# Offset conv of seven images a matmul with the bounding beside it, nested far rows, and rotated shifted copies

**Profiler page.** The page is one execution under the profiler, slowest core; times in us unless marked ns, Lnnn a source line. Parts: engine busy times, 40 slices in busy tenths (PEclk is TensorE's granted clock), DMA queues, the critical chain, the costliest instruction groups (busy, mean ns, idle before and its releaser), DMA issues. The chain is left out here.

```text
span 4581.2 us, 80559 instructions
## 1 busy us (share of the span) xinstructions
PE 3673.3 (80%) x31993; PEld 1530.3 (33%) x31993; DVE 3305.6 (72%) x4227; ACT 1333.8 (29%) x2243; POOL 1655.3 (36%) x1023
## 2 busy tenths in 40 slices
PE   4989898989898989999999999999999764253113
PEld 2434343333333333333333333333333221121000
DVE  3959595959595969696868686878686713988644
ACT  1323232222222222323232223232323213254128
POOL 2626261616161626252525353534342104132000
PEclk9999999999999999999999999999999865677555
DMA  2020202020202020202020202121212144000119
GB/s 52 23 52 22 52 21 53 21 52 21 52 22 52 23 52 22 54 20 54 20 54 20 54 21 54 26 50 27 43 18 41 27 91 122 7 21 14 42 44 374
DMA packets 102741, 216.51 MB, mean 47 GB/s; under 512 B 46488, under 2 KB 83864, under 8 KB 94712
## 3 DMA queue, kind: packets, MB, share of 16 engines
q1 hardware_dynamic: 88600, 172.04, 14.3%
q10 hardware_dynamic: 13728, 38.97, 5.5%
HBM read 72.61 MB, written 60.87 MB: 29 GB/s over the span
## 5 line engine op out<-in xcount | busy, mean ns | idle before, releaser
L1046 DVE TENSOR_TENSOR prods<-pb,windows 128x896 f32<-128x896 f32 x1792 | 1834.7, 1082 | 124.7 <-PE pb L1281 115.6
L1303 PE MATMUL po<-prods,w 64*64 64x448 f32 x14784 | 1749.5, 543 | 12.1 <-ACT taken L776 7.4
L1281 PE MATMUL pb<-parts,sel_p 64*64 64x448 bf16 x7168 | 794.3, 370 | 59.4 <-DVE prods L1046 55.9
L1303 PEld LDWEIGHTS po<-prods,w 64*64 64x64 f32 x14784 | 643.3, 134 | 334.6 <-issue 143.8
L640 POOL TENSOR_SCALAR x_bin<-x_in,bin_s,bin_t 64x784 bf16<-64x784 f32 x240 | 715.9, 2983 | 46.6 <-issue 46.6
L1281 PEld LDWEIGHTS pb<-parts,sel_p 64*64 64x64 bf16 x7168 | 233.8, 106 | 877.9 <-DVE prods L1046 711.8
L776 ACT ACTIVATE taken<-po 64x448 f32<-64x448 f32 x224 | 120.7, 539 | 1065.8 <-PE po L1303 1064.5
L1376 PE MATMUL po<-prods,wdyn 128*64 128x448 f32 x1792 | 353.8, 545 | 13.5 <-DVE x_cur L991 6.9
L649 POOL TENSOR_TENSOR rest<-hat 64x448 f32<-64x448 f32 x112 | 127.4, 1138 | 530.7 <-ACT hat L735 530.7
L1223 PE MATMUL po<-x_bin,w 128*64 128x448 bf16 x2880 | 308.6, 374 | 0.0
L619 POOL TENSOR_TENSOR rstd<-var_eps,neg_half 128x1 f32<-128x1 f32 (+1 forms) x49 | 29.3, 599 | 763.7 <-DVE var_eps L907 761.1
(11 more groups left out here) (178 smaller groups left out, 4114.3 us busy)
## 6 DMA issues: line engine op xcount, KB each, us to landing
x_in<-in_x SPq DMA_DIRECT2D x112, 224.0 KB, 2.8
x_scratch<-x_cur SPq DMA_DIRECT2D x16, 1568.0 KB, 5.1
out<-y SPq DMA_DIRECT2D x16, 1568.0 KB, 18.4
front<-x_scratch SPq DMA_DIRECT2D x12, 1568.0 KB, 13.7
prods<-windows ACTq DMA_DIRECT2D x128, 97.5 KB, 6.2
prods<-windows SPq DMA_DIRECT2D x128, 97.5 KB, 6.7
im<-map_scratch SPq DMA_DIRECT2D x72, 101.4 KB
parts<-high SPq DMA_DIRECT2D x448, 14.0 KB, 1.8
```

The source lines that it names most:

```text
L1046: v.tensor_tensor(duo_slots(c, t).rearrange("p h (r c) -> p h r c", c=W), pb2[(i * BC + c * NDUO + t) % 2][:, :, 0:CH] .rearrange("p h (r ...
L1281: last = mm(bank(i, n, place(t, half))[s * C:(s + 1) * C, :], sel_p[rows_of, 8 * s + t % 8, :], parts[number % 2][rows_of, t // 8, :], sta ...
L1303: last = mm(po[s != half][half * C:(half + 1) * C, 0:CH], w1[rows_of, k, :], at_q, start=q == half, stop=q == NGROUPS - 1)
```

**Timings so far.**

| what | value |
|---|---|
| median of 3 runs | 4578.16 us (4573.12 to 4582.35) |
| the profiled execution's own time | 4582.93 us |
| its span in the trace | 4581.2 us |
| PE busy | 3673.3 us (80%) |
| DVE (VectorE) busy | 3305.6 us (72%) |
| ACT (ScalarE) busy | 1333.8 us (29%) |
| POOL (GpSimd) busy | 1655.3 us (36%) |
| mean DMA rate | 47 GB/s |

**Reference program.**

```python
avgmap = jnp.mean(x, axis=1, keepdims=True)
maxmap = jnp.max(x, axis=1, keepdims=True)
catmap = jnp.concatenate([maxmap, avgmap], axis=1)
off = conv3x3(catmap, w_off) + b_off                # 18 channels: dy, dx of 9 taps
py = ys + ki - 1 + dy;  px = xs + kj - 1 + dx
vals = _bilinear_gather(catmap, py, px)             # zero outside the image
conv = jnp.einsum('bckhw,ock->bohw', vals, w_def.reshape(1, 2, 9)) + b_def
w = sigmoid(batch_norm(conv))                       # over all images and positions
return x * w
```

**Patch.** The offset conv takes seven images in a matmul (126 partitions in and out) in five groups, the last of which overlaps the one before; all five groups have input buffers of their own, and eight PSUM banks are used. VectorE bounds the offsets in this stage, against positions loaded into `low`, instead of GpSimd in `sampling`. The image is zeroed, and the map strips are zeroed and loaded, in this stage too. In `sampling` the far rows are nested conditions that end at the first row out of the range, and a loop is left for what lies further; `far_columns` is the same for columns. The second image's shifted copies of f are issued from the fifth on, round. In `apply_gate` two factor buffers and one x buffer lie in the space of `image`. The constants for the weights of seven images follow from `QN`.

```diff
@@ -173,7 +173,7 @@
 TB = 2 * W
 NTB = HW // TB
 MW = W + 2
-QN = 4
+QN = 7
 OFFC = 18
 WX, WY = 4, 6
 TWICE = 3
@@ -213,11 +213,14 @@
         norm3 = kept("norm3", [P, PAIRS, 2])
         ident = kept("ident", [P, P])
         blocks_one_to_three(nc, a, x_dram, x3_dram, cat_dram, far_dram, norm3, ident, pairs)
-        offsets(nc, a, cat_dram, off_dram, pairs)
         front = kept("front", [P, 2 * RROWS * MW])
+        image = kept("image", [P, IMG])
+        s_zi = keep.enter_context(nc.semaphore("image_zeroed"))
+        s_m = keep.enter_context(nc.semaphore("map_strips_loaded"))
+        offsets(nc, a, cat_dram, off_dram, image, front, s_zi, s_m, pairs)
         s_x = [keep.enter_context(nc.semaphore(f"x3_loaded{n}")) for n in range(GATE_DEPTH)]
-        sampling(nc, a, cat_dram, off_dram, x3_dram, gate_dram, ident, front, s_x, pairs)
-        apply_gate(nc, a, x3_dram, gate_dram, norm3, front, s_x, out, pairs)
+        sampling(nc, a, off_dram, x3_dram, gate_dram, ident, image, front, s_zi, s_m, s_x, pairs)
+        apply_gate(nc, a, x3_dram, gate_dram, norm3, image, front, s_x, out, pairs)
 
 
...
@@ -460,7 +463,9 @@
         def shifted_copies(engine, s, late):
 
             split = (2 + F_EARLY * ROWS) * FW
-            for k, (sy, sx) in enumerate(COPIES):
+            for n in range(len(COPIES)):
+                k = (n + 4 * s) % len(COPIES)
+                sy, sx = COPIES[k]
                 by, q = sy * FW + sx, slice(CM * k, CM * (k + 1))
                 lo, hi = (split, FW * FW) if late else (by, split)
...
@@ -1441,86 +1446,129 @@
                 maps_back(pairs - 1)
 
 
-def offsets(nc, a, cat_dram, off_dram, pairs):
+def offsets(nc, a, cat_dram, off_dram, image, front, s_zi, s_m, pairs):
 
     K, M = 9 * QN * 2, QN * OFFC
-    groups = 2 * pairs // QN
+    firsts = [min(n, 2 * pairs - QN) for n in range(0, 2 * pairs, QN)]
+    NG_OFF = len(firsts)
     with ExitStack() as ctx:
-        im = [ctx.enter_context(nc.sbuf_tensor(f"im{n}", [K, H * MW], F32)) for n in range(2)]
+        im = [ctx.enter_context(nc.sbuf_tensor(f"im{n}", [K, H * MW], F32)) for n in range(NG_OFF)]
         off = [ctx.enter_context(nc.sbuf_tensor(f"off{n}", [M, HW], F32)) for n in range(2)]
+        low = ctx.enter_context(nc.sbuf_tensor("low_bound", [M, HW], F32))
         w = ctx.enter_context(nc.sbuf_tensor("w_off", [K, M], F32))
         b = ctx.enter_context(nc.sbuf_tensor("b_off", [M, 1], F32))
         place_of = ctx.enter_context(nc.sbuf_tensor("place_of", [M, 1], F32))
-        pq = [ctx.enter_context(nc.psum_tensor(f"pq{n}", [M, 512], F32)) for n in range(4)]
-        s_w = ctx.enter_context(nc.semaphore("offset_weights_loaded"))
-        s_im = [ctx.enter_context(nc.semaphore(f"shifted_maps_loaded{n}")) for n in range(2)]
-        s_cv = ctx.enter_context(nc.semaphore("offset_conv_done"))
-        s_of = ctx.enter_context(nc.semaphore("offsets_ready"))
-        s_st = [ctx.enter_context(nc.semaphore(f"offsets_stored{n}")) for n in range(2)]
+        pq = [ctx.enter_context(nc.psum_tensor(f"pq{n}", [M, 512], F32)) for n in range(8)]
+
+        def sem(name):
+            return ctx.enter_context(nc.semaphore(name))
+
+        s_w = sem("offset_weights_loaded")
+        s_pos = sem("positions_loaded")
+        s_z = sem("map_strips_zeroed")
+        s_im = [sem(f"shifted_maps_loaded{n}") for n in range(NG_OFF)]
+        s_cv = sem("offset_conv_done")
+        s_of = sem("offsets_ready")
+        s_cl = sem("offsets_bounded")
+        s_st = [sem(f"offsets_stored{n}") for n in range(2)]
+
+        def cols(c):
+            return slice(c * CH, (c + 1) * CH)
+
+        def load(engine, g):
+
+            src = cat_dram[firsts[g]:firsts[g] + QN].rearrange("n m r c -> (n m) (r c)")
+            for tap in range(9):
+                first = tap // 3 * MW + tap % 3
+                engine.dma_start(im[g][tap * 2 * QN:(tap + 1) * 2 * QN, 0:H * MW - 2],
+                                 src[:, first:first + H * MW - 2]).then_inc(s_im[g], 16)
+
         with nc.Block() as block:
             @block.sync
             def _(sp):
+                load(sp, 0)
                 sp.dma_start(w[:, :], a["w_off"]).then_inc(s_w, 16)
                 sp.dma_start(b[:, :], a["b_off"]).then_inc(s_w, 16)
                 for n in range(QN):
                     sp.dma_start(place_of[n * OFFC:(n + 1) * OFFC, :],
                                  a["gvec"][0:1, 21:21 + OFFC].rearrange("a b -> b a")).then_inc(s_w, 16)
-
-                def load(q, n):
-
-                    src = cat_dram[bass.ds(q * QN, QN)].rearrange("n m r c -> (n m) (r c)")
-                    for tap in range(9):
-                        first = tap // 3 * MW + tap % 3
-                        sp.dma_start(im[n][tap * 2 * QN:(tap + 1) * 2 * QN, 0:H * MW - 2],
-                                     src[:, first:first + H * MW - 2]).then_inc(s_im[n], 16)
-
-                load(0, 0)
-                load(1, 1)
-                with sp.Fori(0, groups // 2 - 1) as j:
-                    for n in range(2):
-
-                        sp.wait_ge(s_cv, (2 * j + n + 1) * NCH)
-                        load(2 * j + 2 + n, n)
+                here = a["base"]
+                for j in range(STRIPS):
+                    sp.dma_start(low[:, j * SP:(j + 1) * SP],
+                                 bass.AP(tensor=here.tensor, offset=j * N * 2 * SP,
+                                         ap=[[0, M // 2], [SP, 2], [1, SP]])).then_inc(s_pos, 16)
+                for g in range(2, NG_OFF):
+                    load(sp, g)
+                sp.wait_ge(s_z, 1)
+                for m in range(2):
+                    for j in range(STRIPS):
+                        r = RELS - j * SROWS
+                        sp.dma_start(front[j * N:(j + 1) * N, (m * RROWS + r) * MW:(m * RROWS + r + H) * MW],
+                                     cat_dram[:, m, 1:1 + H, :].rearrange("n r c -> n (r c)")).then_inc(s_m, 16)
+
+            @block.gpsimd
+            def _(pool):
+                nc.gpsimd.memset(front[:, :], 0.0).then_inc(s_z, 1)
 
             @block.tensor
             def _(pe):
                 pe.wait_ge(s_w, 16 * (2 + QN))
                 shifted = [t[:, :].rearrange("p (r c) -> p r c", c=MW)[:, :, 0:W] for t in im]
-                with pe.Fori(0, groups // 2) as j:
-                    for n in range(2):
-                        pe.wait_ge(s_im[n], (j + 1) * 9 * 16)
-                        for c in range(NCH):
-                            m = n * NCH + c
-
-                            if m >= 4:
-                                pe.wait_ge(s_of, 2 * NCH * j + m - 3)
-                            else:
-                                pe.wait_ge(s_of, 2 * NCH * j)
-                            nc.tensor.matmul(pq[m % 4][:, 0:CH], w[:, :], shifted[n][:, c * ROWS:(c + 1) * ROWS, :],
-                                             start=True, stop=True).then_inc(s_cv, 1)
+                for g in range(NG_OFF):
+                    pe.wait_ge(s_im[g], 9 * 16)
+                    for c in range(NCH):
+                        n = g * NCH + c
+                        if n >= 8:
+                            pe.wait_ge(s_of, n - 7)
+                        nc.tensor.matmul(pq[n % 8][:, 0:CH], w[:, :], shifted[g][:, c * ROWS:(c + 1) * ROWS, :],
+                                         start=True, stop=True).then_inc(s_cv, 1)
 
             @block.scalar
             def _(act):
+                load(act, 1)
                 act.wait_ge(s_w, 16 * (2 + QN))
                 nc.scalar.activation(b[:, :], b[:, :], ACT.Identity, bias=place_of[:, :])
                 act.drain()
-                with act.Fori(0, groups // 2) as j:
-                    for n in range(2):
-
-                        act.wait_ge(s_st[n], 16 * j)
-                        for c in range(NCH):
-                            m = n * NCH + c
-                            act.wait_ge(s_cv, 2 * NCH * j + m + 1)
-                            nc.scalar.activation(off[n][:, c * CH:(c + 1) * CH], pq[m % 4][:, 0:CH], ACT.Identity,
-                                                 bias=b[:, :]).then_inc(s_of, 1)
-                        act.wait_ge(s_of, 2 * NCH * j + (n + 1) * NCH)
-                        act.dma_start(off_dram[bass.ds((2 * j + n) * QN, QN)].rearrange("n c f -> (n c) f"),
-                                      off[n][:, :]).then_inc(s_st[n], 16)
+
+                def store(g):
+                    act.wait_ge(s_cl, (g + 1) * NCH)
+                    new = g * QN - firsts[g]
+                    act.dma_start(off_dram[firsts[g] + new:firsts[g] + QN].rearrange("n c f -> (n c) f"),
+                                  off[g % 2][new * OFFC:, :]).then_inc(s_st[g % 2], 16)
+
+                for g in range(NG_OFF):
+                    if g >= 2:
+                        act.wait_ge(s_st[g % 2], 16 * (g // 2))
+                    for c in range(NCH):
+                        n = g * NCH + c
```

(124 more changed lines are left out.)

**Predicted.** The prediction took TensorE's matmuls to pace the offset stage, and one-by-one far-row and column checks to idle VectorE in the last taps. Its sum was 4578 - 50 - 72 + 8 = 4464 us, 4430 to 4500 in 8 cases of 10.

**Outcome.** New time over old: 0.9676, so faster.

The changed kernel takes 4429.41 us (median of 4 runs, 4423.86 to 4430.62) beside 4575.64 us for the kernel before (4 runs); the ratio is 0.9676, with a 95% interval of 0.9661 to 0.9692. The size is near, but the sum behind it isn't: half of the gain comes from a part that was priced at nothing.

A forecast was written before the change was run, and what follows sets the result against it.

The forecast's parts named there:

- a part that was priced at nothing: Second image's copies of f, issued in rotated order: forecast to be worth nothing.
- TensorE hardly waits on them: Second image's copies of f: the reason given why rotating their issue order should be worth nothing.
- hidden under the taps: Sampling taps: GpSimd's bounding there was taken as already hidden; no gain was counted for its leaving.
- the gap as forecast: Last taps' far loops: of 75.8 us without VectorE work, about 72 us go with nested far rows.
- not 50: Offset stage and the way to the first transpose: about 50 us saved, from 3863 to 3809 us.
- 130 GB/s for loads of 14 partitions: Offset stage's map loads: 130 GB/s instead of 72, so 8.2 MB in five groups take 63 us.
- the stores and strips beside them: Offset stage: stores and map strips beside the loads add some 15 to 20 us; the stage ends near 3800 us.
- 35 matmuls at 954 ns: Offset stage on TensorE: seven images a matmul make 35 matmuls, 33.4 us, so the DMA sets the pace.
- the longer code: Taps on VectorE: longer code and bodies to skip may give back 8 us.
- the other side: Strongest case against: loads stay at 72 GB/s, stage 30 us longer, branching 12 us in nine taps; about 4615 us, slower 0.02.

**Why the prediction was right in its direction and wrong in its sum.**

**The main cause of the 146 us is the issue order of the second image's shifted copies of f, which was forecast as worth nothing.** SyncE issues eight copies for the first image of a pair, a slice of 16 partitions each, and ScalarE eight for the second; the change starts ScalarE's at the fifth slice. With this rotation alone the kernel before went from 4577.1 to 4502.4 us, and without it the changed kernel went from 4429.4 to 4498.2. In the old order SyncE and ScalarE each issue the copy of the same 16 partitions at about the same time. ScalarE's eight issues then take 10.3 us and not 7.6, and it stands between two evictions of f meanwhile; TensorE waits 4.0 us and not 1.3 for the next chunk; and it runs at a granted clock of 0.50 (1.2 GHz) behind that wait, where it keeps 1.00 (2.4 GHz) now. That is 4.8 us a pair, 16 times.

The step that failed was "TensorE hardly waits on them". TensorE's waits for these copies to land are indeed only 5.7 us in all in the kernel before, and the copies land in time in either order. But a DMA also costs the engine that issues it, and here that engine feeds TensorE: its evictions of f waited 166.4 us in all for its own issues, and TensorE 79.7 us for those evictions. Both rows stand in the waits of the kernel before. With the rotation alone the second fell to 36.7 us.

A rotation by one slice, 16 partitions, gave 4488.3 us, only 10 us below no rotation. It doesn't show that neighbouring slices collide: in its trace both queues issue seven of the eight slices within 0.6 us of each other again, while the rotation by four keeps the same slice 3.1 to 4.5 us apart. The Trainium skill says in "SBUF — State Buffer", section "Door 1: The DMA port swizzle", that a partition's DMA port follows from its place within 32 and from the half of 64 it lies in, so that partitions 0 to 63 reach eight ports and 64 to 127 the other eight. By that rule two copies of the same slice share their ports, and two copies 64 partitions apart share none. The times agree (4498.2 us for the same slices, 4429.4 for slices 64 apart); no run shows a port by itself.

**GpSimd's bounding was not hidden, and its leaving is worth 33 to 49 us of the taps.** The prediction called it hidden under the taps, and by the waits it was, for VectorE waited only 3.6 us there for its result. But VectorE was stretched: its 291 instructions of the taps took 401.2 us before and 352.6 after, with the same shapes, and a comparison of 4 by 1 elements took 1.97 us on average and now 0.15. With GpSimd's three instructions a tap put back into the changed kernel it took 4478.0 us and not 4429.4; the taps took 32.5 us longer, with VectorE busy for 384.1 us, and the rest is the first bounding, for which VectorE waited 22.1 us ahead of the taps. The Trainium skill says in "SBUF — State Buffer", section "SBUF: two separate sides", that a VectorE instruction with two inputs from SBUF and a GpSimd instruction share a pair of ports as an exclusive lock. The traces agree: the comparison and the large two-input instructions got faster without GpSimd, while the one-input reductions, 27 of 36 of them beside an instruction of GpSimd, took 957 to 971 ns in both kernels. Two-input instructions of 128 by 784 elements met none of GpSimd's and took some 975 ns in both.

**Nesting the far rows removed the gap as forecast (75.8 us to 3.3), but its code cost 53 us, not 8.** The change replaces loops that ask every candidate row by nested conditions that end at the first row out of the range. With the loops put back the changed kernel took 4444.6 us, so nesting is worth 15 us net; the taps' stretch says 19.6 us. The term that was mis-sized is that of the longer code. Ahead of the copy from PSUM and of the range ends VectorE waits 76.7 us with nesting; with loops it waits 99.6 us there, of which 75.8 are the gap. In the taps 52 packets of instructions are loaded where there were 5 with loops. That these loads are the wait was read from the traces, not tried by itself. The Trainium skill says in "Runtime: NRT & Kernel Launch", section "Instruction fetch mechanics", that a taken branch to a target outside the pages held forces a load before execution goes on, which fits the packets.

**The offset stage gained 9 us and not 50.** To the first range transpose it took 147.3 us before and takes 138.0. The step that failed was the DMA: 130 GB/s for loads of 14 partitions, and the stores and strips beside them for another 15 to 20 us, so that the stage would end some 86 us after its start. It takes 128 us, where it took 124 before. The first 37.2 us moved 107 GB/s with 0.88 of the DMA engines busy, and the first matmul starts only then, 21 us later than before (16.2). In all the stage moves some 21 MB (21.3 MB at 159 GB/s up to 3770 us), not the 8.2 MB of the maps alone. What is gained lies behind the stage, where zeroing, bounding and loading took 23.3 us and now take 10.1. Issuing the weights and positions sooner left the first matmul at 3673 us and gave 4424.2 us, hardly better than 4429.4. ScalarE's wait of 40.0 us for its own stores in this stage is a second possible limit, and was not tried. The forecast also took the two records of each matmul for one: 35 matmuls at 954 ns a record are 66.8 us, not 33.4. That did no harm, since most records took 538 ns and TensorE was busy for 38.0 us.

The four terms by the traces: blocks one to three -78.7, offset stage -9.3, taps -72.4 (of which nesting -19.6 and the rest -52.8, where VectorE's shorter busy time is 48.6), the end +1.3. The forecast had 0, -50, -64 and 0. Two errors of 41 and 44 us too much stood against two of about 79 and 53 us too little, so it is luck that 4464 us lies within 35 us of the measured time. The 4615 us of the other side doesn't follow from its own terms: 30 us more for the stage and nine times 12 us for branching, against 72 saved, make 4578 + 30 + 108 - 72 = 4644 us.

What stays open is why only 31.5 of 48.6 us of VectorE's busy time came back with GpSimd's instructions, and how the rotation's 69 to 75 us divide. TensorE's wait accounts for 43 us of them (79.7 to 36.7); no run separates the clock from the rest.

**What to carry to other kernels.**

Price a DMA on the engine that issues it as well as on the one that waits for its data: look at the duration of the issues and at what that engine should be doing for TensorE, and when two queues move slices at once, keep them far apart in partitions. Here a start 64 partitions apart gave 69 to 75 us, and a start 16 apart gave 10, where the queues slid back onto the same slice. An engine "off the path" may stretch the instructions of the one on it: compare their durations for equal shapes with their shortest, not only the waits. When a loop's dead rounds are unrolled into nested conditions, count the jump over the longer body in every pass, and when a stage goes from matmuls to transfers, take its floor from bytes over the measured rate.

**What the runs showed of the hardware.**

- Eight issues of copies of 16 partitions from ScalarE's queue take 10.3 or 7.6 us, by what SyncE's queue copies at the same time; in the kernel before a single issue took 518 to 2304 ns.
- Two queues that start one slice apart don't stay apart: with a rotation by one they issued the same slice within 0.6 us of each other for seven of the eight slices of the early copies.
- A VectorE comparison of 4 by 1 elements took 1.97 us on average with GpSimd at work beside it, and 0.15 without; one-input reductions took 957 to 971 ns either way.
- Loads of 14 partitions from two queues, with the weights and positions among them, kept 0.88 of the DMA engines busy at 107 GB/s, while loads of 8 from one queue kept 0.50 busy at 71 to 73: 76% more busy share brought about 47% more.
- Nested code with long blocks cost VectorE 53 us in nine taps, with 52 loads of instructions against 5.
